# Down-projection weights converted to bf16 in DRAM by 64 transfers during the gate and up stage

**Profile.** One profiled execution on the slowest core, in us unless ns is written; L12 is line 12 of the kernel. 1 busy time (PEld: TensorE's weight loads), 2 busy tenths in 40 slices (PEclk: granted clock), 3 DMA queues, 4 the chain that ended last, 5 costly groups with the idle time before them and its releaser, 6 DMA issues.

```text
span 3763.9 us, 42445 instructions; the slowest of 8 cores (3754.8 to 3763.9 us)
## 1 busy us (share of the span) xinstructions
PE 3586.0 (95%) x16378; PEld 1609.2 (43%) x16378; DVE 1928.1 (51%) x2362; ACT 340.0 (9%) x562; POOL 187.2 (5%) x320
## 2 busy tenths in 40 slices
PE   4699999999999999999999999998899979997999
PEld 1244444444444444444444444443344434443444
DVE  4755555555555555555555555554455535553554
ACT  0011111111111111111111110000000000000000
POOL 1000000000000000000000000000000000000000
PEclk8799999999999999999999999998999989998999
DMA  9166666666666666666666678889888888888885
GB/s 154 28 106 109 109 109 109 105 105 106 105 105 108 109 109 101 105 106 105 105 104 108 110 140 175 175 174 218 203 185 178 201 229 186 188 204 225 182 189 140
DMA packets 141334, 528.36 MB, mean 140 GB/s; under 512 B 8274, under 2 KB 54994, under 8 KB 112338
## 3 DMA queue, kind: packets, MB, share of 16 engines
q0 software_dynamic: 63936, 312.50, 54.9%
q1 hardware_dynamic: 20578, 106.58, 8.6%
q10 hardware_dynamic: 56624, 106.57, 7.7%
HBM read 731.53 MB, written 106.56 MB: 223 GB/s over the span
## 4 chain that ended last, share of the span: by engine, by line
PE 90%; DMA 7%; DVE 1%; issue 1%; POOL 0%; SPq 0%; DVEq 0%; ACT 0%; ACTq 0%; POOLq 0%
PE ps L260 90%; DMA fx<-hfd 4%; DMA yp<-io 2%; DMA fx<-xf 1%; DVE fx L396 0%; DVE fx L391 0%; POOL fx L148 0%; SPq L183 0%; DVE fx L425 0%; DVE fx L428 0%; DVE fx L409 0%; PE ps L221 0%; PE ps L243 0%; PE ps L248 0%; PE ps L231 0%
## 5 line engine op out<-in xcount | busy, mean ns | idle before, releaser
L260 PE MATMUL ps<-fx,raw 128*128 128x512 f16 (+1 forms) x9280 | 2042.1, 381 | 82.8 <-DMA fx<-hfd 56.4
L260 PE MATMUL ps<-fx,sw 128*128 128x512 f16 (+1 forms) x6960 | 1547.8, 382 | 53.0 <-DMA fx<-hfd 33.0
L260 PEld LDWEIGHTS ps<-fx,raw 128*128 128x128 bf16 x9280 | 910.2, 98 | 1191.0 <-issue 106.7
L260 PEld LDWEIGHTS ps<-fx,sw 128*128 128x128 bf16 x6960 | 684.8, 98 | 892.7 <-issue 84.3
L524 DVE TENSOR_TENSOR td<-ps,tm 128x512 f32<-128x512 f32 x150 | 103.7, 691 | 451.5 <-ACT tm L603 451.5
L374 DVE TENSOR_TENSOR sw<-raw 128x2048 bf16<-128x2048 bf16 (+2 forms) x150 | 178.4, 1189 | 280.0 <-PE ps L260 269.1
L371 DVE TENSOR_TENSOR sw<-raw 128x2048 bf16<-128x2048 bf16 (+2 forms) x150 | 178.1, 1187 | 194.9 <-PE ps L260 194.9
L592 ACT ACTIVATE ta<-ps 128x512 f32<-128x512 f32 x150 | 89.6, 597 | 1879.1 <-PE ps L260 1807.5
L471 DVE TENSOR_TENSOR ta<-ps,ta 128x512 f32<-128x512 f32 x150 | 103.7, 691 | 268.7 <-PE ps L260 268.7
L379 DVE TENSOR_TENSOR raw<-raw 128x2048 bf16<-128x2048 bf16 (+2 forms) x150 | 177.3, 1182 | 0.0
L382 DVE TENSOR_TENSOR raw<-raw 128x2048 bf16<-128x2048 bf16 (+2 forms) x150 | 177.2, 1182 | 0.0
(11 more groups left out here) (74 smaller groups left out, 900.7 us busy)
## 6 DMA issues: line engine op xcount, KB each, us to landing
raw<-gp POOLq DMA_DIRECT2D x86, 1024.0 KB, 15.9
raw<-up POOLq DMA_DIRECT2D x86, 1024.0 KB, 15.1
raw<-dw POOLq DMA_DIRECT2D x64, 896.0 KB, 17.2
yp<-io ACTq DMA_DIRECT2D x48, 1024.0 KB, 15.4
io<-yp SPq DMA_DIRECT2D x48, 1024.0 KB, 5.8
hfd<-io ACTq DMA_DIRECT2D x43, 896.0 KB, 14.1
raw<-wt POOLq DMA_DIRECT2D x32, 1024.0 KB, 13.5
raw<-dw POOLq DMA_DIRECT2D x32, 960.0 KB, 17.5
```

Of the source, the lines that this page charges most:

```text
L260: i = t.matmul(out, w[:, k * 128:(k + 1) * 128], fx[o][:, k * HT:(k + 1) * HT].bitcast(dt), start=(first and k == 0), stop=(k == n - 1), s ...
```

**Old kernel.**

| what | before |
|---|---|
| median of 2 runs | 3766.5 us |
| the profiled execution | 3765.49 us, span 3763.9 us on the slowest core |
| TensorE busy | 3586.0 us (95%) |
| TensorE idle until a hidden-state load (`fx<-hfd`) landed | 56.4 + 33.0 = 89.4 us |
| queue q0 (all of GpSimd's loads) | 312.50 MB, 54.9% of the time of the 16 DMA engines |
| HBM read, written | 731.53 MB, 106.56 MB |
| mean granted TensorE clock | 0.976 |

**Reference program.**

```
xn  = layernorm(x)                               # x: 8192 x 4096
gate = silu((xn @ gate_w.T) * gate_s)            # gate_w: int32, 11008 x 4096
up   = (xn @ up_w.T) * up_s                      # up_w:   int32, 11008 x 4096
ffn  = ((gate * up) @ down_w.T) * down_s         # down_w: int32, 4096 x 11008
out  = x + (xn @ weight.T + bias) + ffn          # weight: float32, 4096 x 4096
```

**Modification.** A new DRAM tensor `dwb` holds the down weights in bf16. Behind the loads of each of the units 4 to 67, GpSimd issues one transfer on the same queue from `dw` to `dwb`, DRAM to DRAM, with the conversion: 128 rows of 5,504 elements, 2.82 MB read and 1.41 MB written. The down units load from `dwb` in place of `dw`, with no conversion and half the bytes read; the first of them waits until all 64 transfers are done.

```diff
+    dwb = nc.dram_tensor("dwb", [NOUT, 128, 4, NPAIR * 128], BF16, kind="Internal").ap()
...
+    s_cv = sem("s_cv")
...
-                    src = dw[p, :, :, CH0[c] * 128:(CH0[c] + CHN[c]) * 128]
+                    src = dwb[p, :, :, CH0[c] * 128:(CH0[c] + CHN[c]) * 128]
+                if u == U_DN:
+                    g.wait_ge(s_cv, 16 * NOUT * 4)
...
                 g.dma_start(raw[sl][:, 2 * n:4 * n].rearrange("p (b n) -> p b n", b=2),
                             src[:, 2:4, :]).then_inc(s_rawb[sl], 16)
+                if 4 <= u < 4 + 4 * NOUT:
+
+                    p, b = divmod(u - 4, 4)
+                    g.dma_start(dwb[p, :, b, :], dw[p, :, b, :]).then_inc(s_cv, 16)
```

**Estimate beforehand.** TensorE was taken to set the pace up to the down units, with conversions pushing DMA just over that limit. 3766 + 166 - 13 - 35 gave about 3885 us, 8 in 10 between 3760 and 4010.

**Outcome.** The kernel now needs 4.5% more time.

The ratio of the kernel after to the kernel before is 1.0453, with a 95% interval of 1.0435 to 1.0472: 170 us slower. Executions in which one or both halves of the chip ran at a lower clock are left out of this and of all comparisons; the others lie at 3922.5 to 3946.0 us, the profiled execution at 3930.97 us.

The account below looks back on a forecast made before the run.

Parts of the forecast that it names:

- TensorE sets the pace before, with a third of the DMA idle: Up to the down units: TensorE busy for all of 500 us, DMA engines at 63%, one unit taking 24.2 us.
- A conversion costs 9.4 us, with an allowance 11.5: Behind each of 64 units: 9.4 us per conversion at 150 GB/s as lower bound; with more memory traffic, likely 26.8 us per unit.
- The allowance of a third for memory traffic: Added per conversion because memory traffic per unit grows from about 4.7 to 8.9 MB: a third more, 12.5 us.
- the worst case: Units with a conversion: 27.8 us each at worst, from 12.5 us per conversion, against about 26.8 us likely.
- 166 us lost, less 13 us that the prefetch absorbs: 153 us: Units with conversions: 2.6 us lost in each of 64, 166 us, less some 13 us absorbed by prefetching three units deep.
- 35 us given back at the three chunk starts: Down chunk starts: cheaper weights beside the hidden-state loads give back perhaps 10 to 12 us per chunk, 35 us in all.
- The strongest way out, conversions that fit into the idle third: Units with conversions: these fit into idle DMA, overlapped by their own latency; only the gain stays, 3730 us; no separate chance.

**Why the prediction had the side right and the size too small.**

The prediction was 3885 us; the kernel is slower by 4.5%, about 3938 us.

**The main cause, shown.** While the 64 conversions run, the DMA path is full, and a unit takes 28 us in place of 24.2. The DMA share in the trace rises from 0.63 to 1.01 and TensorE does 1973 matmuls in 500 us in place of 2318. With the conversions alone, and the down loads as before, the kernel took 3982 us, 216 us over the 3766 us of before. With the same 64 conversions behind two of every three units, TensorE was busy for all of 500 us in the gate and up stage and the kernel took about 3795 us. So what cost the time was not the number of the conversions, but that they came faster than the DMA had room. That kernel still lost 64 us before the down chunks, all among the attention units: 29 us once, where these reuse the buffers of the last hidden-state stores, and the rest in shorter waits where the last conversions run beside the loads and stores of these units.

**TensorE sets the pace before, with a third of the DMA idle.** Right: 24.2 us of matmuls against 15.3 us of DMA per unit on the slowest core, and down to 13.1 us (a share of 0.54) on the others.

**A conversion costs 9.4 us, with an allowance 11.5.** This term was too small; it is the mis-sized term of the sum. The 9.4 us came from converting loads into SBUF, at 150 GB/s of written bytes. The allowance of a third for memory traffic was the right idea and gave 12.5 us, but the prediction took 26.8 us per unit as likely and kept 27.8 us for the worst case. Measured: 28 us at a full DMA, less the 15.5 us that a unit took before on the slowest core, leaves about 12.5 us per conversion (15 us with the 13.1 us of the core with the lowest share). So the worst case of the prediction is what came. The reason, from a run with a plain copy in place of each conversion: reading 2.82 MB and writing 2.82 MB cost more than the conversion, which reads as much and writes half (32 against 28 us per unit), and both come to about 320 GB/s of DRAM bytes, 8.88 and 10.29 MB per unit, on each core. A load into SBUF puts only what it reads on DRAM; a DRAM to DRAM transfer puts both sides there. So at a full DMA the price is counted in DRAM bytes: 4.23 MB per conversion, about as many as the unit's own weights. With plain copies of 1.41 MB in place of the conversions, 7.47 MB per unit, the kernel took the time of before, which agrees: that needs 309 GB/s. Below a full DMA the bytes alone do not give the share of the engines: it was 0.80 to 0.90 with these copies and 0.96 to 0.98 with conversions behind two of three units, at the same 7.47 MB. Why that is so was not tried. Whether the limit is the memory or the core's own 16 engines at work between two DRAM addresses stays open too: all eight cores ran in every run.

The Trainium skill's page "HBM Reference", section "Specifications (TRN2)", gives about 358 GB/s per core when both cores of a pair stream. By that figure 8.88 MB would be an estimated 24.8 us per unit, a loss of some 40 us over 64 units; the measured 320 GB/s decides.

**166 us lost, less 13 us that the prefetch absorbs: 153 us.** Measured 213 us up to the end of the attention units. The mis-sized term explains it: 3.6 to 3.8 us for each of 64 units (27.8 to 28 us less 24.2) is 230 to 243 us, of which some 17 to 30 us were absorbed, since the first 230 us of the units, with their first conversions, show no wait. The prediction had 2.6 us per unit and 13 us absorbed. By engine, TensorE stood still for 163 of the 213 us, and for the other 50 us it was busy longer with the same matmuls, at a mean granted clock of 0.96 while the conversions ran, in place of 1.00.

**35 us given back at the three chunk starts.** The mechanism held in part: 48 us by the two traces from the end of the attention units on (1183 to 1135 us), 36 to 60 us between the kernels with and without the bf16 loads, and 19 to 56 us when only those loads were changed. TensorE's wait for the hidden state fell from 89.4 to 52.7 us. The prediction priced the hidden-state loads alone, at 10 to 12 us per chunk, and they gave 9 us each (136.0 to 107.9 us in the chain). It had no term for the store of the partial result that stands ahead of them, though it named it: these stores gave 6 us per chunk (83.1 to 64.5 us). All this is small because TensorE never waited for the down weights themselves: the queue's share fell by nearly half, and only what stood beside the stores and loads at the chunk starts came back as time. The 13 us more that came back hide a part of the 60 us more that were lost; that the forecast is off by only some 50 us owes that much to luck.

**The strongest way out, conversions that fit into the idle third.** It did not happen at one conversion per unit. It did happen with conversions behind two of three units, for as long as gate and up ran.

**The rival, late stores.** In the trace TensorE's waits lead, from 828 us on, to hidden-state stores that land after some 110 us in place of 14, which looks like a cause of its own. The evidence is against it as the main one: the pace is the same before 828 us, where the chain runs through the weight loads (4.06 and 4.01 matmuls per us); the time per unit follows the bytes, 28 us with conversions and 32 us with copies of 2.82 MB; and with conversions behind two of three units the stores still took 44 us and TensorE lost nothing during gate and up. But 44 us are less than the 93 us that two buffers leave a store, and 110 us are more; no run freed the stores from their buffers, so how much of the 213 us would be left without this wait was not measured.

**What to carry to other kernels.**

Before putting work into idle DMA time, price it in DRAM bytes, reads plus writes (here at 320 GB/s per core), and add it to what each stage already moves: an idle third took two transfers per three units and not three. Then a larger saving elsewhere counts only where something waits for it: here halving the down loads freed a quarter of the DMA and was worth 1%. And when the chain of waits changes its object and the pace does not change with it, look for what both objects share.

**What the runs showed of the hardware that was not expected.**

- A DRAM to DRAM transfer that converts (2.82 MB read, 1.41 MB written) cost about 12.5 us of a full DMA (28 us per unit less 15.5), a plain copy of 2.82 MB about 16.5 us (32 us per unit less 15.5), and one of 1.41 MB about 6.2 us where the DMA was not full.
- A store of 896 KB on another queue landed after 110 us in place of 14 when the software queue was full, after 44 us with conversions behind two of three units and after 22 us with copies of 1.41 MB. Its packets are of about 1 KB (9.18 MB in 9,120 packets), those of the software queue of about 8 KB (178.79 MB in 22,029); what makes it land so late was not tried by itself.
- TensorE's busy time rose from 3586.0 to 3622.8 us with the same matmuls: after a wait the granted clock is at 1.2 GHz for a while (behind the 7 us wait that ends at 1133.17 us it is 0.50 up to 1137.17 us and 1.00 again from 1139.17 us, and 32 matmuls took 9.11 us there, 7.07 us otherwise). With a full DMA setting the pace this should cost little by itself; no run shows it apart.
- The same weight loads took 48.2% to 58.4% of the engines on the eight cores of the kernel before, from 800 to 1300 us, at the same pace and the same bytes within 1%; a share read on one core is good to a fifth.
